# Attention and a ternary FFN on one core: x loaded to its own place, another order in the opening

**Profiler page.** The page is one execution under the profiler, slowest core; times in us unless marked ns, Lnnn a source line. Parts: engine busy times, 40 slices in busy tenths (PEclk is TensorE's granted clock), DMA queues, the critical chain, the costliest instruction groups (busy, mean ns, idle before and its releaser), DMA issues.

```text
span 634.3 us, 11971 instructions
## 1 busy us (share of the span) xinstructions
PE 610.6 (96%) x4119; PEld 316.8 (50%) x4150; DVE 531.0 (84%) x934; ACT 424.3 (67%) x622; POOL 411.8 (65%) x431
## 2 busy tenths in 40 slices
PE   7999999999999999798899999999999999999995
PEld 6655555556555565454344444444444444444441
DVE  3588888888888888668999999999999999999981
ACT  4656666667888888585757676666767575757552
POOL 5655555555555555335787777878787878787771
PEclk9999999999999999999899999999999999999998
DMA  7455554555779998631534345435453444445353
GB/s 226 140 142 137 145 158 133 145 150 141 183 197 259 204 238 210 161 60 34 75 83 92 84 91 85 92 87 95 89 97 82 101 76 100 79 95 93 83 84 83
DMA packets 156299, 77.86 MB, mean 123 GB/s; under 512 B 114256, under 2 KB 138832, under 8 KB 155984
## 3 DMA queue, kind: packets, MB, share of 16 engines
q1 hardware_dynamic: 155952, 76.97, 52.7%
q10 hardware_dynamic: 288, 0.13, 0.1%
HBM read 41.42 MB, written 8.39 MB: 79 GB/s over the span
## 4 chain that ended last, share of the span: by engine, by line
PE 46%; DVE 36%; POOL 11%; issue 3%; ACT 1%; DMA 1%; POOLq 0%; DVEq 0%; ACTq 0%
DVE w_in L903 11%; DVE PT L903 11%; POOL h L379 11%; DVE peak_c L910 6%; PE SS L610 6%; PE Y L649 6%; PE SS L601 5%; PE O L633 5%; PE Y L650 5%; PE Y L651 5%; PE TD L637 4%; DVE peak_x L880 3%; PE SS L734 2%; PE TD L590 2%; PE O L744 2%
## 5 line engine op out<-in xcount | busy, mean ns | idle before, releaser
L379 POOL TENSOR_TENSOR h<-PT,w_in 128x1024 f32<-128x1024 f32 x64 | 151.3, 2364 | 53.1 <-ACT PT L537 27.5
L734 PE MATMUL SS<-w_up,xqT 128*128 128x512 bf16 x673 | 157.2, 381 | 3.3 <-DVE PT L903 2.5
L543 ACT ACTIVATE h<-h,quant_h 128x1024 f32<-128x1024 f32 x64 | 70.1, 1141 | 103.5 <-DVE quant_h L927 103.5
L734 PEld LDWEIGHTS SS<-w_up,xqT 128*128 128x128 bf16 x688 | 66.1, 98 | 85.9 <-DVE PT L903 8.9
L910 DVE TENSOR_REDUCE peak_c<-h 128x1 f32<-128x1024 f32 x64 | 77.7, 1214 | 16.0 <-POOL h L379 15.8
L734 PE MATMUL TD<-w_up,xqT 128*128 128x512 bf16 x329 | 79.4, 382 | 2.2 <-DVE PT L903 1.8
L441 ACT ACTIVATE PT<-SS 128x1024 f32<-128x1024 f32 x64 | 62.1, 1023 | 27.6 <-PE SS L616 27.5
L786 DVE TENSOR_REDUCE m<-SS 128x8 f32<-128x1024 f32 x64 | 75.2, 1218 | 4.4 <-PE SS L601 4.4
L537 ACT ACTIVATE PT<-PT 128x1024 f32<-128x1024 f32 x64 | 67.2, 1049 | 8.5 <-DVE PT L903 5.5
L318 POOL TENSOR_SCALAR minus_mu<-mean_var 128x1 f32<-128x1 f32 x32 | 6.2, 192 | 91.4 <-DVE var_eps L779 88.5
L744 PE MATMUL O<-w_down,hT 128*128 128x512 bf16 x251 | 59.1, 387 | 4.9 <-DMA hT<-w_in 4.6
(11 more groups left out here) (103 smaller groups left out, 1145.2 us busy)
## 6 DMA issues: line engine op xcount, KB each, us to landing
h<-in_x SPq DMA_DIRECT2D x32, 256.0 KB, 2.8
w_in<-in_L_ffn_gate_w SPq DMA_DIRECT2D x32, 256.0 KB, 3.5
w_in<-in_L_ffn_val_w SPq DMA_DIRECT2D x32, 256.0 KB, 3.8
w_in<-in_L_ffn_out_w SPq DMA_DIRECT2D x32, 256.0 KB, 4.5
out<-y_out SPq DMA_DIRECT2D x32, 256.0 KB, 2.2
v_in<-in_ctx SPq DMA_DIRECT2D x32, 64.0 KB, 4.3
k_side<-in_ctx SPq DMA_DIRECT2D x30, 64.0 KB, 2.6
X<-in_L_xattn_Wc SPq DMA_DIRECT2D x1, 1024.0 KB, 7.5
```

What stands on the lines that cost most here:

```text
L379: pool.tensor_tensor(h[t.half][:, part, :], gate[:, part, :], val[:, part, :], ALU.mult).then_inc(h_ready, 1)
L543: act.activation(half_h, half_h, ACT.Identity, bias=ROUND, scale=quant_h[:, t.n % 4:t.n % 4 + 1]).then_inc(hr_ready, 1)
L734: last = pe.matmul(pairs[n % 3][:, c, :], xqT[:, t.half, k * P:(k + 1) * P], w_up[:, part, k, columns], start=(k == 0), stop=(k == KD - 1))
```

**Timings so far.**

| | before |
|---|---|
| median of 3 runs | 637.04 us (636.33 to 637.45) |
| the profiled execution | 636.07 us, of which its span is 634.3 us |
| TensorE (PE) busy | 610.6 us, 96% |
| VectorE (DVE) busy | 531.0 us, 84% |
| ScalarE (ACT) busy | 424.3 us, 67% |
| GpSimd (POOL) busy | 411.8 us, 65% |
| mean granted TensorE clock | 0.992 of full speed |

**Task.**

```python
# x: 32 tiles of 128 x 512; ctx: 32 tiles of 128 x 128, keys and values alike; fp32
x = x + attention(layernorm(x), ctx, ctx) @ Wc.T + bc     # 16 heads of 32, 4 groups; softmax over 128 keys
x = x + ffn(layernorm(x))
# ffn: out(silu(gate(x)) * val(x)), hidden 2048; each of the three linear maps rounds its input to
# 8 bits by row and its weights to -1, 0, 1 by the mean of their absolute values
```

**Change tried.** x is loaded straight into `X`, with a semaphore for each of four consecutive tiles, and b_c is added in place in a function of its own. W_c is loaded ahead of b_c. TensorE computes the scores of tile 1 right after the maxima of tile 0, turns all four blocks of W_c in one go through the banks DEN, Y, O and DEN again, and x of tile 2 through the bank O. VectorE copies two of the four blocks of W_c, which ScalarE did before. Four unread products, and 16 each at the end of steps 0 and 1, are left out. Step 0 is written out.

```diff
-                    wait(sp, bc_added, t.n - 1)
-                    sp.dma_start(xs[:, t.half:t.half + 1, :], ...).then_inc(x_in[t.half], 16)
+                    wait(sp, var_ready, t.n - 3)
+                    if t.n == TILES - 3 * KD:
+                        sp.wait_ge(wc_placed, PER_GROUP)
+                    sp.dma_start(X[:, t.n:t.n + 1, :], ...).then_inc(x_in[t.n % 4], 16)
...
-            straight(0, 2, load_x)
+            straight(0, 3, load_x)
+            sp.dma_start(wc_in, w_c.rearrange("(r p) c -> p r c", p=P)).then_inc(w_c_in, 16)
+            straight(2, 3, load_k)
             sp.dma_start(bc[:], b_c.unsqueeze(0).to_broadcast([P, D])).then_inc(b_in, 16)
-            sp.dma_start(wc_in, w_c.rearrange("(r p) c -> p r c", p=P)).then_inc(w_c_in, 16)
+            straight(3, 4, load_x)
             straight(0, 2, load_v)
...
# GpSimd, the opening
-            straight(0, 2, ln)
+            straight(0, 3, ln)
+            straight(0, 1, add_bc)
             straight(0, 1, low_m)
+            straight(1, 2, add_bc)
             low_wc(0)
-            straight(2, 3, ln)
+            straight(1, 2, low_m)
             low_wc(1)
-            straight(0, 1, step)
+            straight(3, 4, ln)
+            straight(2, 3, add_bc)
             low_wc(2)
+            straight(2, 3, low_m)
             low_wc(3)
-            straight(1, 30, step)
+            straight(4, 5, ln)
+            straight(3, 4, add_bc)
+            straight(0, 1, low_o)
+            straight(4, 5, add_bc)
+            straight(2, 30, step)
...
# ScalarE, the opening: the blocks 2 and 3 of W_c are no longer placed here
             for r in range(KD):
+                if r == 1:
+                    straight(1, 2, place_q)
                 act.activation(wc_perm[:, r, :]...).then_inc(wc_permuted, 1)
-            straight(1, 2, place_q)
+            straight(2, 3, place_k)
+            straight(2, 3, place_q)
             place_wc(0)
             place_wc(1)
...
# TensorE, the opening
             straight(0, 1, scores)
             straight(1, 2, turn_q)
-            turn_wc(0)
-            turn_wc(1)
+            pe.wait_ge(maxed, 2)
+            straight(1, 2, scores)
+            straight(0, 1, turn_m)
             pe.wait_ge(k_placed, 2)
-            keep_awake(Y, 4)
-            straight(0, 1, turn_m)
-            def last_wc(t):
-                turn_wc(2)
-                turn_wc(3)
-            def awake(t):
-                pe.wait_ge(k_placed, t.n + 3)
-                keep_awake(Y, 16)
-            straight(0, 1, lambda t: step(t, last_wc, awake))
-            pe.wait_ge(wct_ready, PER_GROUP)
-            straight(1, 2, lambda t: step(t, nothing, awake))
-            straight(2, 16, step)
+            straight(2, 3, turn_k)
+            straight(2, 3, turn_q)
+            for hd in range(PER_GROUP):
+                turn_wc(hd)
+            straight(0, 1, turned_scores)
+            straight(0, 1, less_maxima)
+            straight(1, 2, turn_m)
+            straight(1, 16, step)
...
# VectorE, the opening
-            straight(0, 2, ln_stats)
-            straight(0, 1, lambda t: maxima(t, 0))
-            straight(0, 1, lambda t: maxima(t, 1))
+            def place_wc(hd):
+                dve.wait_ge(wc_turned, hd + 1)
+                dve.tensor_copy(wcH[:, hd, :], wc_bank[hd][:])
+                dve.tensor_copy(wc_t[:, hd, :], wc_bank[hd][:]).then_inc(wct_ready[1], 1)
+            straight(0, 3, ln_stats)
+            straight(0, 2, both_maxima)
             straight(0, 1, place_m)
-            straight(2, 3, ln_stats)
-            straight(0, 16, step)
+            place_wc(2)
+            straight(1, 2, place_m)
+            straight(3, 4, ln_stats)
+            place_wc(3)
+            straight(1, 16, step)
```

More of the change, by code:

```diff
@@ L90, in build @@
         h0 = sb("h0", [P, CH, D])
-        xs = h0[:, 0:2, :]
         rden_b = h0[:, 2, :]
@@ L150, in build @@
         consts, w_c_in, b_in, b_up_in, bo_in = sem("consts"), sem("w_c_in"), sem("b_in"), sem("b_up_in"), sem("bo_in")
-        wc_permuted, wc_turned, wct_ready, wc_placed = sem("wc_permuted"), sem("wc_turned"), sem("wct_ready"), sem("wc_placed")
-        x_in = [sem(f"x_in{n}") for n in range(2)]
+        wc_permuted, wc_turned, wc_placed = sem("wc_permuted"), sem("wc_turned"), sem("wc_placed")
+        wct_ready = [sem("wct_ready_act"), sem("wct_ready_dve")]
+        x_in = [sem(f"x_in{n}") for n in range(4)]
         k_got = [sem(f"k_got{n}") for n in range(2)]
@@ L188, in build, with q_bank @@
         early = TILES // 2
+        def q_bank(t):
+            return O if t.n == 2 else T
+        wc_bank = (DEN, Y, O, DEN)
         @block.sync
@@ L194, in load_x @@
                 if t.there():
-                    wait(sp, bc_added, t.n - 1)
-                    sp.dma_start(xs[:, t.half:t.half + 1, :], x[bass.ds(t.n, 1)].rearrange("t p n -> p t n")).then_inc(x_in[t.half], 16)
+                    wait(sp, var_ready, t.n - 3)
+                    if t.n == TILES - 3 * KD:
+                        sp.wait_ge(wc_placed, PER_GROUP)
+                    sp.dma_start(X[:, t.n:t.n + 1, :], x[t.n:t.n + 1].rearrange("t p n -> p t n")).then_inc(x_in[t.n % 4], 16)
             def load_k(t):
@@ L242, in between @@
                 loads(t, t.n + 2 - WCHUNKS, weights_used)
-            straight(0, 2, load_x)
+            straight(0, 3, load_x)
+            sp.dma_start(wc_in, w_c.rearrange("(r p) c -> p r c", p=P)).then_inc(w_c_in, 16)
+            straight(2, 3, load_k)
             sp.dma_start(bc[:], b_c.unsqueeze(0).to_broadcast([P, D])).then_inc(b_in, 16)
-            sp.dma_start(wc_in, w_c.rearrange("(r p) c -> p r c", p=P)).then_inc(w_c_in, 16)
+            straight(3, 4, load_x)
             straight(0, 2, load_v)
-            straight(2, 3, load_k)
-            straight(2, 3, load_x)
             straight(3, 4, load_k)
-            straight(3, 4, load_x)
+            straight(4, 5, load_x)
             straight(0, 2, lambda t: load_w(t, t.n))
-            straight(4, 5, load_x)
             straight(0, 2, first_pass)
@@ L322, in ln, with add_bc @@
                     pool.tensor_scalar(xn[:, t.half, :].rearrange("p (h g d) -> p g h d", h=PER_GROUP, g=GROUPS),
-                                       xs[:, t.half, :].rearrange("p (g h d) -> p g h d", g=GROUPS, h=PER_GROUP),
+                                       X[:, t.n, :].rearrange("p (g h d) -> p g h d", g=GROUPS, h=PER_GROUP),
                                        minus_mu[:, u], rstd[:, u], ALU.add, ALU.mult).then_inc(xn_ready, 1)
-                    if isinstance(t.n, int) and t.n == 0:
+            def add_bc(t):
+                if t.there():
+                    if t.n == 0:
                         pool.wait_ge(b_in, 16)
-                    if isinstance(t.n, int) and t.n >= TILES - 3 * KD:
-                        pool.wait_ge(wc_placed, PER_GROUP)
-                    pool.tensor_tensor(x_tile(t), xs[:, t.half, :], bc[:], ALU.add).then_inc(bc_added, 1)
+                    pool.wait_ge(xn_ready, t.n + 1)
+                    pool.tensor_tensor(X[:, t.n, :], X[:, t.n, :], bc[:], ALU.add).then_inc(bc_added, 1)
             def low_m(t):
@@ L340, in low_wc @@
             def low_wc(hd):
-                pool.wait_ge(wct_ready, hd + 1)
+                pool.wait_ge(wct_ready[hd // 2], hd % 2 + 1)
                 pool.tensor_tensor(wcL[:, hd, :], wc_t[:, hd, :], wcH[:, hd, :].bitcast(fp32), ALU.subtract).then_inc(wc_placed, 1)
@@ L390, in step @@
                 ln(t.ahead(3))
+                add_bc(t.ahead(3))
                 low_o(t.ahead(-1))
@@ L434, in place_q @@
                     act.wait_ge(q_turned, t.n + 1)
-                    act.activation(q_places[t.n % 3], T[:], ACT.Copy).then_inc(q_placed, 1)
+                    act.activation(q_places[t.n % 3], q_bank(t)[:], ACT.Copy).then_inc(q_placed, 1)
             def exps(t, pair):
@@ L492, in place_wc @@
                 act.wait_ge(wc_turned, hd + 1)
[L493 to L499, removed]
+                act.activation(wcH[:, hd, :], wc_bank[hd][:], ACT.Copy)
+                act.activation(wc_t[:, hd, :], wc_bank[hd][:], ACT.Copy).then_inc(wct_ready[0], 1)
             straight(0, 1, place_k)
@@ L505, in _ @@
             for r in range(KD):
+                if r == 1:
+                    straight(1, 2, place_q)
                 act.activation(wc_perm[:, r, :].rearrange("p (h g d) -> p h g d", h=PER_GROUP, g=GROUPS),
                                wc_in[:, r, :].rearrange("p (g h d) -> p h g d", g=GROUPS, h=PER_GROUP), ACT.Copy).then_inc(wc_permuted, 1)
-            straight(1, 2, place_q)
+            straight(2, 3, place_k)
+            straight(2, 3, place_q)
             place_wc(0)
             place_wc(1)
-            straight(0, 1, opening)
+            straight(0, 1, lambda t: exps(t, 0))
+            straight(0, 1, lambda t: exps(t, 1))
+            for part in range(3):
+                sum_abs(Tile(0, 0), part)
```

(64 more changed lines are left out.)

**Predicted.** The prediction took TensorE to bound the steady attention tiles, so the opening's saving would reach the end: 3.6 + 1.0 = 4.6 us, less some 0.3 us for GpSimd's new order; 637.0 - 4.3 = 632.7 us, range 630.6 to 635.2.

**After the run.** Change in run time: -0.36%.

| | before | after |
|---|---|---|
| median of 20 runs | 637.49 us (635.87 to 640.84) | 636.09 us (632.68 to 637.8) |
| ratio | | 0.9964, 95% interval 0.9947 to 0.998 |
| the profiled execution | 636.07 us, span 634.3 us | 635.64 us, span 633.9 us |
| mean granted TensorE clock | 0.992 | 0.987 |

The change makes the kernel faster, by 1.40 us in the medians and by 2.3 us by the ratio (0.0036 of 637.49). The forecast was 4.3 us.

The account below looks back on a forecast made before the run.

Parts of the forecast that it names:

- What the opening saves should reach the end unreduced: After about 40 us each attention tile takes TensorE roughly 8.1 us almost without gaps, so the opening's saving carries through whole.
- The unread products, 3.6 us: Tiles 0 and 1: leaving out the 32 products ending each lets the next scores start about 1.8 us earlier each time.
- The new order, 1.0 us: Opening: tile 1's maxima end near 16 instead of 18.05 us; W_c turns and copies leave 1.0 of those 2 us.
- the forecast sum of 4.6: Opening: 3.6 us from leaving out unread products plus 1.0 us from tile 1's earlier maxima, before 0.3 us for GpSimd's order.
- The gaps that I see are near 2 us ... so I hold it unlikely: Opening: TensorE's gaps near 2 us are shorter than the earlier stretch that lowered its clock, so a fall is unlikely.
- The counter-case: Opening: without unread products, some 7 us of work runs at half speed, adding 7 us, near 639.7; unlikely, slower 0.06.
- x loaded directly: nothing: Attention tiles: direct loading frees buffers early, but a steady tile waits for TensorE, not for x; gain nothing.

**Why the prediction was wrong.**

The main cause of the measured outcome: the change shortens the opening by about 3.2 us, and 2.5 (by the ratios) to 2.8 us (by the medians) are lost where attention gives way to the FFN, because TensorE's clock falls to half speed there at a place where no later wait takes the loss in. With TensorE kept busy in two waits there, by 20 products that nobody reads, the changed kernel took 633.26 us in place of 636.09; the same products did nothing for the kernel before (637.37 beside 637.86 us).

- **"What the opening saves should reach the end unreduced": the step that failed.** It holds through the 28 tiles that follow (3.22 us ahead at tile 3, 3.28 at tile 31). At the hand-over 0.75 us go first: TensorE's burst after a wait of 3.66 us ran at half speed from its start, and the exponentials behind it lead by 2.52 us only. Then TensorE waits 2.35 and 3.54 us for VectorE in the FFN's first tiles, the clock is at 0.50 from 309 to 312 us, and the changed kernel goes from 2.36 us ahead to 0.40 us behind. From there it wins back 0.69 us only (0.29 ahead at the last tile), as the kernel before loses 0.37 us near 384 us and 0.25 us near 591 us. The profile before had shown the same two waits; the prediction took in only the steady steps.
- **The unread products, 3.6 us: right for the opening.** Each of the first two steps ended in 16 of them (32 in the profile's count). Left out alone, in the old order, they brought the scores of tile 3 from 32.53 to 29.03 us, which is 3.50 us, and the kernel from 637.37 to 634.73 us, both with the 20 products in the FFN's first tiles.
- **The new order, 1.0 us: in the opening right only while the clock holds.** In the changed kernel it adds nothing there (the scores of tile 3 start at 29.05 us, as with the products alone left out): the clock was 0.66 from 20 to 25 us, and the products with the values took 1.93 us, not 1.06. With 7 unread products in each of TensorE's two waits for the exponentials, the scores of tile 3 started at 27.75 us, 4.5 us before the 32.27 of the kernel before: the forecast sum of 4.6. Little of that last 1.30 us reached the end, 633.02 us for 633.26. The order is also no gain by itself: with the products of the first two steps put back, and the FFN's first tiles filled, the changed kernel took 639.62 us; a W_c copy on VectorE now stands behind work that waits for those products, and TensorE waits 2.22 us for it.
- **"The gaps that I see are near 2 us ... so I hold it unlikely": wrong.** After a wait of 1.86 us, and another of 1.88 us 8 us earlier, the clock fell in the opening. The counter-case, that the thinner opening loses 7 us to half speed and the time ends at 639.7 us, named the right mechanism, but the wrong place and size: the profiled run has 3.41 us at half speed in the opening, which cost 1.30 us there, and 6.83 us from 307.7 on, and keeping the clock up in the FFN's first tiles gave 2.8 us back.
- **x loaded directly: nothing**, as forecast, so far as the steady attention steps show it: one takes as long as before. No run tried it alone.
- **The total, near by luck.** With the FFN's first tiles filled in both, the kernels are 4.1 us apart (637.37 and 633.26), near the forecast 4.3, but not by its sum. Their profiles are 5.0 us apart: 3.48 us of that are there at the scores of tile 3, 0.67 come up to the FFN's first product, as the kernel before has the longer stretch at half speed at the hand-over in this profile (the clock is 0.50 from 268 to 272 us), 0.60 come in the FFN and the rest in the last tile.

The Trainium skill ("TensorE: Matmul & The Clock Gate", Part 1) says that the throttled clock is the default state which activity lifts, and that the slow stretch of one and the same kernel differs between runs with the moment at which the kernel starts. The runs agree that it differs: in one set of 21 runs of the kernel before, those with a mean granted clock of 0.991 or 0.992 took 635.88 to 636.66 us and the two with 0.986 took 640.22 and 640.96. The moment of the start shows in no run.

Still open: why the kernel before is spared at the FFN's start. In its profile the fall came one wait earlier, where a later wait took it in. With the products alone left out and the FFN's start not filled the median was 635.93 us, 1.2 us above that with it filled, but the ratios to the kernel before, 0.9957 and 0.9952, don't differ beyond their intervals; so whether the new order brings the loss or the earlier end of attention is not shown. The wait of 3.66 us at the end of attention was filled in no run.

**What to carry to other kernels.**

Work that nobody reads may be holding TensorE's clock: before it is taken out, look for every wait of TensorE on the shorter schedule, and keep as much of it as fits into the wait (here 8 and 12 products in waits of 2.35 and 3.54 us, of which 0.56 and 0.46 us were left, gave 2.8 us). Time saved early is worth what the last stage hand-over leaves of it; compare the same point of the program in both profiles, stage by stage, to see where it is lost. In these profiles a stretch at half speed cost time where no later wait of TensorE took it in, and nothing where one did.

**What the runs showed that was not expected.**

- The clock fell after waits of about 2 us: in the changed kernel's opening after 1.88 and 1.86 us, while TensorE was busy for 3.12 of the 5 us from 10 us on and 3.00 of the next 5.

```profile
12.42 1.17 PE L620 MATMUL SS<-kT,qT 32*128 32x128 f32 x32 [1.88 <-DVE m L803]
...
20.21 1.40 PE L620 MATMUL SS<-k_side,xqT 32*128 32x128 f32 x32 [1.86 <-ACT PT L458]
```

- The last tile's 16 products with `w_down` come after a wait of 4.6 us for a transpose by DMA, and run partly at half speed in every profile: 5.0 to 6.3 us in place of 3.62.
- The FFN loses time at two places in all four profiles of the old order (some 0.35 us ahead of tile 7's products with `w_down`, 0.25 us ahead of tile 27's), and at most 0.05 us there in the four of the new one. VectorE stands there for 0.30 and 0.18 us though it waits for nothing that the profile shows, as in the kernel before:

```profile
377.30 1.28 DVE L903 SCALAR_TENSOR_TENSOR w_in<-TD,step_x,b_up 128x1024 f32<-128x1024 f32 x1 [0.30 <-issue]
...
590.19 1.28 DVE L903 SCALAR_TENSOR_TENSOR PT<-TD,step_x,b_up 128x1024 f32<-128x1024 f32 x1 [0.18 <-issue]
```

That is some 0.6 us of the changed kernel's gain, and no run shows which part of the change brings it.
